# Layer 0's output projection, routing, scatter, shared expert and weight folding: five stages, or one stage in steps of a tile

## The diff under test

The five stages become one, `moe_stream`, a pipeline of 23 steps. In step s TensorE projects tile s-1, turns the normalised tile s-2, makes the logits of s-3 and the ranks of s-4, and VectorE makes the slots of s-5; steps 6 to 13 also fold two heads of layer 1's weights each, and steps 14 to 21 take two tiles each through the shared expert. Slots come from running counts: the counts stay in two PSUM banks, to which each tile adds its one-hot picks by 18 bf16 products of 64 columns (12 in the first tile); an overflow tile is opened for an expert when its running total passes its bound, and numbered in order of opening. GpSimd issues a tile's six scatters as soon as its slots are there. Further: ScalarE instead of GpSimd joins the heads, and instead of VectorE it takes the folded weights and the logits out of PSUM; the bias is added by a product over 128 rows instead of one; x is loaded in four parts; PSUM tiles that were double are single.

The removed functions stand above. Of the new one:

```diff
+def layer0_moe(nc, m, c, a, att, x_dram, x, slot, weight, slots, cleared, l1_weight):
...
         over_table = l.sb("over_table", [1, NOVER + 1], mybir.dt.int32)
...
+        moe_stream(nc, m, c, a, att, x_dram, x, slot, weight, over_table, slots, cleared, *l1_weight)
         with ExitStack() as ctx2:
...
+def moe_stream(nc, m, c, a, att, x_dram, x, slot, weight, over_table, slots, cleared, w_a, w_q, w_o1, kv_gain, rope):
+
+    HEADS_AT, CHUNKS_AT = 6, 14
+    STEPS = CHUNKS_AT + T // 2 + 1
+    PAIR = 2 * P
...
+            @block.gpsimd
+            def _(pool):
...
+                pool.wait_ge(cleared, 16 * 8)
+                for t in range(T):
+                    pool.wait_ge(d["xn_done"], t + 1)
+                    pool.wait_ge(d["slot_done"], t + 1)
+                    for j in range(TOPK):
+                        pool.indirect_dma_start(slots, bass.IndirectOffsetOnAxis(ap=slot[:, t, j:j + 1], axis=0),
+                                                xn[:, t, :], None).then_inc(d["scattered"], 16)
+                pool.wait_ge(d["scattered"], 16 * T * TOPK)
...
+                def output(t):
+                    if t == 0:
+                        pe.wait_ge(d["o_loaded"], 32)
+                    pe.wait_ge(d["at_copied"], t + 1)
+                    reuse(pe, d["added"], t, 1)
+                    if t >= CHUNKS_AT + 1:
+                        pe.wait_ge(d["sy_added"], 2 * (t - CHUNKS_AT) - 1)
+                    for k in range(DK):
+                        pe.matmul(y_ps[:, 0:D], attT[:, t % 2, k, :], w_o[:, k, :], start=k == 0, stop=False)
+                    pe.matmul(y_ps[:, 0:D], c.ident[:, 0:1].to_broadcast([P, P]), bias_o[:, :], start=False, stop=True
+                              ).then_inc(d["y_done"], 1)
...
+                def ranks(t):
+                    pe.wait_ge(d["pick_done"], t + 1)
+                    if t == 0:
+                        pe.wait_ge(d["made"], 5)
+                        pe.wait_ge(d["upper_made"], 1)
+                        pe.matmul(rank_ps[:, 0:NE], c.ident[:, :], first_slot[:, :], start=True, stop=True)
+                        pe.matmul(tot_ps[:, 0:NE], c.ident[:, :], first_slot[:, :], start=True, stop=True)
+                    else:
+                        pe.wait_ge(d["ranked"], t)
+                        for j in range(TOPK):
+                            pe.matmul(rank_ps[:, 0:NE], upper[:, :], pick[:, (t - 1) % 3, j, :], start=False, stop=True,
+                                      skip_group_check=True)
+                    for j in range(TOPK):
+                        i = pe.matmul(tot_ps[:, 0:NE], ones[:, :], pick[:, t % 3, j, :], start=False, stop=True,
+                                      skip_group_check=True)
+                    i.then_inc(d["tot_done"], 1)
+                    for j in range(TOPK):
+                        i = pe.matmul(rank_ps[:, 0:NE], lower[:, :], pick[:, t % 3, j, :], start=False, stop=True,
+                                      skip_group_check=True)
+                    i.then_inc(d["rank_done"], 1)
...
+                def shared_up(n):
+                    if n == 0:
+                        pe.wait_ge(d["s_loaded"], LOADS)
+                        pe.wait_ge(d["padded"], 1)
+                        pe.wait_ge(d["abs_read"], H1)
+                        pe.wait_ge(d["out_read"], H1)
+                    reuse(pe, d["hid_done"], n, 1)
+                    expert_up(pe, wgv, xT[:, :, n * PAIR:(n + 1) * PAIR], up_ps).then_inc(d["up_done"], 1)
...
+                for s in range(STEPS):
+                    h, n = 2 * (s - HEADS_AT), s - CHUNKS_AT
+                    if 0 <= s - 1 < T:
+                        output(s - 1)
+                    if 0 < h <= H1:
+                        head(h - 1)
+                    if 0 <= n < T // 2:
+                        shared_up(n)
+                    if 0 <= s - 2 < T:
+                        turn_x(s - 2)
+                    if s < T:
+                        turn_attended(s)
+                    if s == 0:
+                        turn_router()
+                    if 0 <= h < H1:
+                        turn_head(h)
+                    if 0 <= s - 3 < T:
+                        logit(s - 3)
+                    if 0 <= h < H1:
+                        head(h)
+                    if 0 <= s - 4 < T:
+                        ranks(s - 4)
+                    if 0 <= h < H1:
+                        turn_head(h + 1)
+                    if n > 0:
+                        shared_down(n - 1, 0)
+                        shared_down(n - 1, 1)
...
+                def join(t):
+                    reuse(act, d["at_turned"], t, 2)
+                    g = t // TB * 4
+                    act.activation(att_now[:, t % 2, :].rearrange("p (g n) -> p g n", g=4), att[:, g:g + 4, t % TB, :], ACT.Copy
+                                   ).then_inc(d["joined"], 1)
...
+                for s in range(STEPS):
+                    h, n = 2 * (s - HEADS_AT), s - CHUNKS_AT
+                    if s == 0:
...
+                    if 0 < h <= H1:
+                        read_head(h - 1)
+                    if h == 0:
+                        act.wait_ge(d["w_loaded"], 16 * 8)
+                        for k in range(2):
+                            act.activation(w_q[:, k, :, R:KV], q_b[:, k, :, DN:DN + DR], ACT.Copy, scale=q_gain[:, k:k + 1])
+                    if 0 <= n < T // 2:
+                        gates(n)
+                    if 0 <= s - 2 < T:
+                        copy_x(s - 2)
+                    if 0 < s < T:
+                        copy_attended(s)
+                        if s + 1 < T:
+                            join(s + 1)
...
+                        copy_logits(s - 3)
+                    if 0 <= h < H1:
+                        read_head(h)
+                    if 0 <= s - 1 < T:
+                        deviation(s - 1)
+                    if 0 <= h < H1:
+                        copy_head(h + 1)
+
+                act.wait_ge(d["shift_done"], 1)
+                act.activation(owned[:, :, :], logits[:, :, :], ACT.Exp).then_inc(d["exp_done"], 1)
+                act.wait_ge(d["tsh_done"], 1)
+                act.activation(top_exp[:, :, :], top_exp[:, :, :], ACT.Exp).then_inc(d["texp_done"], 1)
...
+                def choose(t):
+                    dve.wait_ge(d["log_copied"], t + 1)
+                    dve.max(top[:, t, :], logits[:, t, :]).then_inc(d["top_done"], 1)
+                    dve.wait_ge(d["top_done"], t + 1)
+                    dve.max_index(index[:, t, :], top[:, t, :], logits[:, t, :]).then_inc(d["index_done"], 1)
+                    dve.wait_ge(d["index_done"], t + 1)
+                    dve.tensor_copy(index_f[:, t, :], index[:, t, :]).then_inc(d["indf_done"], 1)
+                    dve.wait_ge(d["indf_done"], t + 1)
+                    if t >= 3:
+                        dve.wait_ge(d["rank_done"], t - 1)
+                        dve.wait_ge(d["chosen_done"], t - 2)
+                    dve.tensor_tensor(pick[:, t % 3], iota_e[:, :].unsqueeze(1).to_broadcast([P, TOPK, NE]),
+                                      index_f[:, t, 0:TOPK].unsqueeze(2).to_broadcast([P, TOPK, NE]), ALU.is_equal
+                                      ).then_inc(d["pick_done"], 1)
+
+                def put(t):
+
+                    dve.wait_ge(d["tot_done"], t + 1)
+                    if t:
+                        dve.wait_ge(d["bound_done"], t)
+                        dve.wait_ge(d["offset_done"], t)
+                        dve.wait_ge(d["opened_done"], t)
+                    dve.tensor_tensor(new[:, :], tot_ps[:, 0:NE], bound[:, 1], ALU.is_gt).then_inc(d["new_done"], 1)
+                    dve.tensor_tensor(jump[:, 0], opened[:, :], offset[:, :], ALU.add).then_inc(d["jump_done"], 1)
+                    dve.wait_ge(d["new_done"], t + 1)
+                    dve.tensor_tensor_scan(count[:, t % 2], new[:, :], new[:, :], 0.0 if t == 0 else count[:, (t - 1) % 2, NE - 1:NE],
+                                           ALU.add, ALU.max).then_inc(d["count_done"], 1)
+                    dve.wait_ge(d["rank_done"], t + 1)
+                    dve.tensor_tensor(beyond[:, :, :], rank_ps[:, 0:NE].unsqueeze(1).to_broadcast([P, 2, NE]), bound[:, :, :],
+                                      ALU.is_ge).then_inc(d["beyond_done"], 1)
+                    dve.wait_ge(d["count_done"], t + 1)
+                    dve.scalar_tensor_tensor(history[:, t], count[:, t % 2], float(P), new[:, :], ALU.mult, ALU.mult
+                                             ).then_inc(d["hist_done"], 1)
+                    dve.wait_ge(d["beyond_done"], t + 1)
+                    dve.scalar_tensor_tensor(bound[:, 1], new[:, :], float(P), bound[:, 1], ALU.mult, ALU.add
+                                             ).then_inc(d["bound_done"], 1)
+                    dve.wait_ge(d["hist_done"], t + 1)
```

(271 more changed lines are left out.)

427 lines of the change are left out of this document (215 added, 212 removed).

## The program it belongs to

```python
x = x + (a @ Wo + bo)                      # layer 0: a is the attention's output
h = layernorm(x)
scores = softmax(h @ w_router.T)           # 64 experts
topw, topi = top_k(scores, 6)
routed = sum_e combine[:, e] * swiglu(h, wg[e], wv[e], wo[e])
x = x + routed + swiglu(h, swg, swv, swo)  # the shared expert, inner width 176
...
w_o_abs = einsum('rhd,hde->hre', w_uv, w_o3)   # layer 1, folded into its weights
q_abs   = einsum('bshd,rhd->bshr', q_nope, w_uk)
```

## The kernel as it stood

| | |
|---|---|
| Time, median of 3 runs | 2415.12 us |
| The profiled execution's own time | 2414.56 us |
| Its span | 2413.3 us |
| TensorE matmul busy | 2062.5 us (85%) |
| VectorE busy | 1299.5 us (54%) |
| ScalarE busy | 1102.9 us (46%) |
| GpSimd busy | 689.4 us (29%) |
| Last output of the attention to the first operation of the experts | 631.9 to 901.4 us |

### Its profile

One profiled execution on the slowest core, in us unless ns is written; L12 is line 12 of the kernel. 1 busy time (PEld: TensorE's weight loads), 2 busy tenths in 40 slices (PEclk: granted clock), 3 DMA queues, 4 the chain that ended last, 5 costly groups with the idle time before them and its releaser, 6 DMA issues. The chain is left out here.

```text
span 2413.3 us, 38131 instructions
## 1 busy us (share of the span) xinstructions
PE 2062.5 (85%) x10675; PEld 1329.8 (55%) x10740; DVE 1299.5 (54%) x2746; ACT 1102.9 (46%) x2238; POOL 689.4 (29%) x788
## 2 busy tenths in 40 slices
PE   4877999999860769999974999999789999997698
PEld 1442233322340438888862457777555677775587
DVE  4776888885036233434435766666435555553433
ACT  0672577777410102222221457777424677772322
POOL 0221000000102750020005247777500466661100
PEclk7895899999755589999996989999899899998899
DMA  7943000000102427787742101111100011112000
GB/s 211 289 74 53 2 0 0 0 1 1 40 2 63 170 93 216 224 253 230 221 145 70 35 19 47 46 50 43 45 1 0 10 32 26 29 31 70 0 18 18
DMA packets 186794, 173.73 MB, mean 72 GB/s; under 512 B 20707, under 2 KB 171605, under 8 KB 185686
## 3 DMA queue, kind: packets, MB, share of 16 engines
q1 hardware_dynamic: 174614, 143.23, 21.5%
q0 software_dynamic: 10720, 29.44, 3.8%
q10 hardware_dynamic: 1376, 0.02, 0.0%
HBM read 96.15 MB, written 61.60 MB: 65 GB/s over the span
## 5 line engine op out<-in xcount | busy, mean ns | idle before, releaser
L2480 POOL TENSOR_TENSOR w_rest<-work,w_head 128x512 fp32r<-128x512 f32 (+3 forms) x384 | 395.4, 1042 | 224.9 <-ACT w_head L2437 220.8
L769 DVE TENSOR_REDUCE half_max<-m_ps 128x1 f32<-128x512 f32 x512 | 316.6, 683 | 53.2 <-PE m_ps L694 52.7
L2326 DVE TENSOR_REDUCE piece_max<-m_ps 128x1 f32<-128x512 f32 (+3 forms) x384 | 201.3, 549 | 205.2 <-PE m_ps L2253 161.3
L823 ACT ACTIVATE weights<-s_ps 128x512 f32<-128x512 f32 x512 | 266.2, 604 | 99.6 <-PE s_ps L709 99.6
L2433 ACT ACTIVATE work<-s_ps 128x512 f32<-128x512 f32 (+3 forms) x384 | 187.4, 488 | 102.6 <-PE s_ps L2281 78.6
L2437 ACT ACTIVATE w_head<-work 128x512 fp32r<-128x512 f32 (+3 forms) x384 | 201.3, 524 | 56.9 <-PE o_ps L2290 46.7
L694 PE MATMUL m_ps<-kT,qT 96*128 (+1 forms) x512 | 211.9, 417 | 6.0 <-DVE half_max L769 4.2
L709 PE MATMUL s_ps<-qT,kT 99*128 (+1 forms) x512 | 190.8, 385 | 7.3 <-ACT weights L823 7.3
L2290 PE MATMUL o_ps<-w_head,lat_head 128*128 128x512 f32 (+3 forms) x384 | 184.3, 480 | 1.5 <-POOL w_rest L2480 1.3
L1026 PE MATMUL ex_up_ps<-rowsT,ex_wgv 128*128 128x256 f32 (+1 forms) x768 | 178.5, 383 | 3.1 <-DMA ex_wo<-in_L_ffn_wo_dram 2.2
L1026 PEld LDWEIGHTS ex_up_ps<-rowsT,ex_wgv 128*128 128x128 f32 (+1 forms) x768 | 143.6, 187 | 27.2 <-DMA ex_wo<-in_L_ffn_wo_dram 1.6
(11 more groups left out here) (361 smaller groups left out, 4112.6 us busy)
## 6 DMA issues: line engine op xcount, KB each, us to landing
slots<-zero SPq DMA_DIRECT2D x8, 3456.0 KB, 27.5
rows<-slots SPq DMA_DIRECT2D x64, 256.0 KB, 2.8
slots<-ex_out SPq DMA_DIRECT2D x64, 256.0 KB, 2.1
ex_wgv<-in_L_ffn_wg_dram SPq DMA_DIRECT2D x72, 176.0 KB, 2.8
ex_wgv<-in_L_ffn_wv_dram SPq DMA_DIRECT2D x72, 176.0 KB, 3.3
ex_wo<-in_L_ffn_wo_dram SPq DMA_DIRECT2D x72, 128.0 KB, 3.1
oT<-work SPq DMA_DIRECT2D x64, 128.0 KB
w_down<-l_inverse SPq DMA_DIRECT2D x32, 256.0 KB, 3.9
```

The costliest lines, as they stand in the source:

```text
L769: dve.tensor_reduce(half_max[:, u:u + 1], m_ps[:, BANK[u], :], AX.X, ALU.max).then_inc(max_done, 1)
L823: act.activation(w[:, s % 2 * 4 + j, :], s_ps[:, BANK[4 * s + j], :], ACT.Exp, scale=HD ** -0.5).then_inc(w_done, 1)
L2326: dve.tensor_reduce(piece_max[:, qt, k0 // 512:k0 // 512 + 1], m_ps[:, r % 2, 0:n], AX.X, ALU.max).then_inc(d["max_done"], 1)
L2480: pool.tensor_tensor(w_rest[:, s % 3, c0:512], w[:, s % 3, c0:512], w_head[:, s % 3, c0:512], ALU.subtract).then_inc(d["w_rest_done"], 1)
```

## A guess before measuring

With the scatter hidden, the slowest engine in each of 23 steps bounds the joined stage: 36, 103, 36 and 44 us, about 219 instead of 268, some 50 less. Predicted kernel time 2362 us, between 2312 and 2402.

## Measured

New time over old: 0.9595, so faster.

The changed kernel takes 2315.93 us (median of 8 runs, 2314.59 to 2321.23) where the kernel before, measured beside it, takes 2414.66 us: 0.9595 of its time, 95% interval 0.9585 to 0.9606, 98.7 us less. The forecast was 2362 us with a range of 2312 to 2402: the right side, at the lower edge of the range.

The account below looks back on a forecast made before the run.

Parts of the forecast that it names:

- The main cause: Joined stage: the scatter begins about five steps in, so its 123 us hide behind the rest; stage 219 us instead of 268.
- TensorE's clock in the steps with two heads: Eight steps with two heads each: 2,816 columns at half clock, 13 us a step with ranks and a wait, 103 us.
- the better case: Steps with heads at full clock: VectorE's 8 to 9 us would set them, and the gain would be near 85 us.
- 0 to 5: Start of the joined stage: five short steps and one full one, 36 us.
- 14 to 16, projection and shared expert: Joined stage: three steps with projection and shared expert, 12 us each.
- 17 to 22: End of the joined stage: six closing steps, 44 us.
- VectorE's step: VectorE in each step: some 20 small operations a tile and the gaps, estimated at 7.5 us.
- The way to the other side: Joined stage: clock 0.50 throughout, each wait adding up to 2 us; stage 282 us, kernel 2429 us; chance of slower 0.07.

## Looking back

### Why the prediction was right in its side and short by half in its size

**The main cause, as forecast: the scatter runs beside the stage instead of behind it.** GpSimd's first scatter starts 26.9 us after the attention instead of 136.7, and the experts wait for the last one; from the attention to the experts the time fell from 269.5 to 175.2 us. Shown by holding the scatter until all 16 tiles had their slots, with everything else of the change in place: 2423.6 us (one run), against 2315.9 for the changed kernel and 2410.6 for the kernel before. Without the early scatter the rest of the change gains nothing, as the weight folding and the shared expert, which ran beside the scatter before, then run ahead of it. How much of the early start is due to the running counts and how much to the joined steps was not separated.

**The step that failed: TensorE's clock in the steps with two heads.** The forecast took the 0.50 that the projection and the weight folding had before, 13 us a step and 103 us for eight; it named the full clock, with 8 to 9 us a step, only as the better case. From 688 on the clock was 1.00, and the last five of these steps took 6.4 us each; before that TensorE ran at 0.50 to 0.72 behind a wait of 13.8 us for layer 1's weights, which the forecast had left out. With both the eight took 67.5 us. The price at half clock was about right: with the bias added through one row in the changed kernel, the same step at 0.50 took 11.4 us. The level was wrong, since the forecast read the clock as a property of that work; in the projection it hung on one product. Its one-row bias held a TensorE that was busy 20 of 20 us at 0.50; through 128 rows, with nothing else of the change, the clock was 1.00, a tile fell from 3.47 to 1.51 us and the kernel before from 2410.6 to 2384.0 us. The diff had that edit in it, and the forecast passed over it. In the joined stage that product is not the whole answer: put back there, the clock was 0.50 in the first steps, but 1.00 from 704 to 736; what raised it then is not shown.

All terms were read from the times at which VectorE writes a tile's slots (the attention's end at 631.7; the slots of steps 5, 13 and 16 at 657.5, 725.0 and 752.5; VectorE's end at 795.6; the experts at 806.9). The forecast counted from the first transpose, 1.3 us behind the attention's end in the kernel before:

| Steps | Forecast us | Measured us |
|---|---|---|
| 0 to 5 | 36 | 25.8 |
| 6 to 13, two heads each | 103 | 67.5, of it 13.8 waiting for weights |
| 14 to 16, projection and shared expert | 36 | 27.5 |
| 17 to 22 | 44 | 43.1 |
| Last landing and hand-over | left out | 11.3 |
| Sum | 219 | 175.2 |

The first six steps were over-priced in part for the same reason (the clock was 0.89 from 640 to 656). The two terms that were left out, 25 us, took back part of what the clock gave. Without them the time would be near 2291 us by this sum (an estimate), outside the forecast range of 2312 to 2402; that it lies inside, by 4 us, is in part luck.

**VectorE's step was over-priced too.** The forecast was 7.5 us a tile; in steps of 6.4 us it was busy 18.6 of 20 us (700 to 720) and TensorE 19.3 of 20, so neither leaves much room in these steps.

**The way to the other side did not come.** The forecast's case for a slower kernel needed 0.50 throughout the stage and longer waits between the engines. Even the one-row bias put back into the joined stage gave 0.50 only in its first steps, and cost some 8 us.

**What sets the end now.** Leaving the scatters out gave 2307.1 us, 6 to 9 us less. The scatter's issues, 124 us with their gaps, and the steps of TensorE and VectorE beside them end within 1.1 us of each other (796.7 and 795.6); what the scatter adds is mostly the 10.2 us from the end of its last issue to the experts, where VectorE stood 0.8 us with the scatters left out. The wait for the weights was 13.8 us in this execution and 7.8 in those with the scatter held and left out. How much an earlier arrival would bring, or a wait for the two loads that the transposes read instead of all eight, was not tried; nor were the other edits of the change, such as ScalarE joining the heads.

The Trainium skill, page "TensorE: Matmul & The Clock Gate", Part 1, names two levels, half and full, with the gate set by how busy the array has been. This trace agrees on the levels (0.50 and 1.00); a TensorE that the records show busy for 20.00 of 20 us did not get the full clock in the kernel before, and there the measurement decides.

### What to carry to other kernels

If a slow engine's transfers wait only because they need a total over all tiles, look for a running form of that total; then the transfers can start when the first tile is through. To see what such a reordering is worth, hold the transfers back again and leave everything else: here that gave all of the 98.7 us back. Before carrying a low granted clock over to new code, ask which instruction keeps it low; in the projection one product over a single row was enough, and replacing it alone gave 26.6 us.

### What the runs showed of the hardware that was not expected

- A stream of products that the records show as busy 20.00 of 20 us ran at 0.50 while one of its three accumulating products had one row of weights, and at 1.00 when that product had 128 rows, 127 of them meeting zeros. A tile gained more than a factor of two (3.47 to 1.51 us); what is beyond two is not explained by these rows. In the joined stage one such product a step did not keep the clock down: it was 1.00 from 704 to 736.
- From the end of GpSimd's last scatter issue to the next stage it took 10.2 to 10.3 us in all five kernels that scatter. In the changed kernel the DMA engines moved nothing in the last 9 of them; with the scatters left out VectorE stood 0.8 us there. What fills the time is not shown.
- The weight folding, with 64 and 96 rows or columns in its products, ran at 0.50 while it was alone (20.00 of 20 us busy in the kernel before) and at 1.00 mixed with the projection and the transposes of 128. Which of the two keeps it up was not isolated.
- GpSimd's indirect issues kept their pace beside a VectorE that was busy 18.6 of 20 us: 1.29 us each, 1.28 before. The Trainium skill, page "DMA: Bandwidth & Descriptors", section "SWDGE vs HWDGE vs iDMA", says that for transfers issued from GpSimd its cores compute the descriptors in software. The trace agrees so far that GpSimd is busy about 1.0 us with each.
